# Node-major or graph-major operands of the gate products in a graph network block

**Profiler page.** One profiled execution on the slowest core, in us unless ns is written; L12 is line 12 of the kernel. 1 busy time (PEld: TensorE's weight loads), 2 busy tenths in 40 slices (PEclk: granted clock), 3 DMA queues, 4 the chain that ended last, 5 costly groups with the idle time before them and its releaser, 6 DMA issues.

```text
span 348.0 us, 6301 instructions
## 1 busy us (share of the span) xinstructions
PE 321.0 (92%) x2110; PEld 312.8 (90%) x2110; DVE 271.3 (78%) x713; ACT 225.3 (65%) x457; POOL 25.0 (7%) x34
## 2 busy tenths in 40 slices
PE   4987588989896999999999999999999999999993
PEld 4876577979895999999999999999999999999992
DVE  6599997868976688986798598877898688665365
ACT  1666786796585558785679658765879559537131
POOL 6100200200003000200020000200020000000000
PEclk9899999999998999999999999999999999999999
DMA  6990087090094101930075103830094100010001
GB/s 139 260 212 19 1 193 171 32 211 2 0 217 118 31 2 30 211 101 24 0 168 141 57 2 90 173 101 3 2 210 102 36 16 2 1 47 15 2 4 57
DMA packets 28835, 27.87 MB, mean 80 GB/s; under 512 B 2538, under 2 KB 20468, under 8 KB 28676
## 3 DMA queue, kind: packets, MB, share of 16 engines
q1 hardware_dynamic: 27848, 27.01, 33.8%
q0 software_dynamic: 96, 0.07, 0.5%
q10 hardware_dynamic: 860, 0.40, 0.4%
HBM read 23.27 MB, written 4.19 MB: 79 GB/s over the span
## 4 chain that ended last, share of the span: by engine, by line
PE 70%; issue 13%; SPq 4%; ACT 4%; DMA 3%; POOL 2%; DVE 2%; ACTq 0%; POOLq 0%; DVEq 0%
PE banks L1326 12%; PE banks L1327 11%; PE banks L1328 11%; PE banks L1193 9%; PE banks L1194 9%; PE banks L1195 9%; DMA hidden_bias<-in_L_gnn_b_hh 3%; PE banks L1319 3%; PE banks L1276 3%; SPq L298 2%; POOL rstd L373 1%; SPq L305 1%; PE banks L1248 1%; ACT x_norm L435 1%; PE banks L1299 1%
## 5 line engine op out<-in xcount | busy, mean ns | idle before, releaser
L1193 PE MATMUL banks<-a_hi,w_hi 128*128 128x248 f32 (+2 forms) x328 | 93.1, 284 | 6.8 <-DVE w_lo L943 4.2
L1194 PE MATMUL banks<-a_lo,w_hi 128*128 128x248 f32 (+2 forms) x328 | 91.1, 278 | 0.0
L1195 PE MATMUL banks<-a_hi,w_lo 128*128 128x248 f32 (+2 forms) x328 | 91.0, 278 | 0.0
L1193 PEld LDWEIGHTS banks<-a_hi,w_hi 128*128 128x128 f32 x328 | 61.9, 189 | 8.6 <-issue 6.7
L1194 PEld LDWEIGHTS banks<-a_lo,w_hi 128*128 128x128 f32 x328 | 61.9, 189 | 0.5
L1195 PEld LDWEIGHTS banks<-a_hi,w_lo 128*128 128x128 f32 x328 | 61.8, 188 | 0.0
L563 ACT ACTIVATE place<-banks 128x512 f32<-128x512 f32 (+1 forms) x33 | 19.0, 580 | 37.1 <-PE banks L1328 36.4
L890 DVE SCALAR_TENSOR_TENSOR place<-place,banks 128x256 f32<-128x256 f32 (+1 forms) x33 | 13.6, 412 | 31.0 <-ACT place L563 30.8
L558 ACT ACTIVATE banks<-gate_bias 128x512 f32<-128x512 f32 x64 | 35.2, 598 | 0.6 <-DVE place L896 0.5
L373 POOL TENSOR_TENSOR rstd<-var_eps,halves 128x8 f32<-128x8 f32 (+1 forms) x9 | 15.3, 1702 | 213.5 <-DVE var_eps L742 213.5
L1326 PE MATMUL banks<-w_hi,h_hi 128*128 128x384 f32 x64 | 27.3, 426 | 3.4 <-ACT banks L558 3.4
(11 more groups left out here) (154 smaller groups left out, 781.0 us busy)
## 6 DMA issues: line engine op xcount, KB each, us to landing
adj_in<-in_adj SPq DMA_DIRECT2D x64, 256.0 KB, 6.2
place<-in_x SPq DMA_DIRECT2D x32, 64.0 KB, 2.4
out<-x_slot SPq DMA_DIRECT2D x32, 64.0 KB
out<-place SPq DMA_DIRECT2D x30, 64.0 KB
x_slot<-in_x SPq DMA_DIRECT2D x28, 64.0 KB, 2.2
place<-in_L_gnn_conv_w SPq DMA_DIRECT2D x1, 1088.0 KB, 9.0
place<-in_L_gnn_w_ih SPq DMA_DIRECT2D x1, 384.0 KB, 7.8
x_slot<-in_x ACTq DMA_DIRECT2D x4, 64.0 KB, 2.4
```

Of the source, the lines that this page charges most:

```text
L1193: pe.matmul(out, w_hi[:, mat, :], hi, start=start, stop=False)
L1194: pe.matmul(out, w_hi[:, mat, :], lo, start=False, stop=False)
L1195: final = pe.matmul(out, w_lo[:, mat, :], hi, start=False, stop=stop)
```

**Timings so far.**

- time, median of 3 runs: 350.38 us (349.63 to 350.75)
- profiled execution: 349.96 us, span 348.0 us
- TensorE matmul busy: 321.0 us (92%)
- VectorE busy: 271.3 us (78%)
- ScalarE busy: 225.3 us (65%)
- mean granted clock of TensorE: 0.988
- a steady iteration, 159 to 197 us: matmul busy 37.99 of 38, VectorE 31.23, ScalarE 27.14
- 85 to 115 us: matmul busy 25.32 of 30, granted clock 0.94
- longest wait of TensorE: line 1326 for ScalarE's seed (line 558), 3.4 us, once

**Task.**

```python
h = jnp.maximum(_layernorm(x, axis=-1), 0.0)
x = x + _L0_gnn_ref(h, adj, ...)

def _L0_gnn_ref(x, mask, ...):
    xc = jnp.transpose(x, (0, 2, 1))
    h = jax.nn.relu(_bn(_conv1d(xc, conv1_w, 0), bn1_g, bn1_b, bn1_m, bn1_v))
    h = _bn(_conv1d(h, conv2_w, 8), bn2_g, bn2_b, bn2_m, bn2_v)      # 17 taps
    x_conv = jnp.transpose(jax.nn.relu(h + xc), (0, 2, 1))
    s = x @ w_se.T + b_se
    sq = jnp.sum(s * s, axis=-1)
    dist = sq[:, :, None] + sq[:, None, :] - 2.0 * jnp.einsum('bnd,bmd->bnm', s, s)
    A = jnp.exp(-dist) * mask
    msg = jax.nn.relu(x @ w_msg.T + b_msg)
    x_nmp = jnp.einsum('bnm,bmd->bnd', A, msg)
    gi = jnp.concatenate([x_conv, x_nmp], axis=-1) @ w_ih.T + b_ih
    gh = x @ w_hh.T + b_hh
    # r, z: sigmoid of gi + gh;  n = tanh(gi_n + r * gh_n)
    return (1.0 - z) * n + z * x
```

**Change tried.** The six data tiles are stored graph by graph, so that a graph's stationary operand is contiguous. For this the transposes write graph by graph; ScalarE takes `h_hi` and `h_g` from the bank as it is, and `h_f`, which VectorE's residual reads node by node, with the order turned (`h_flat` in place of `h_by_graph`). `conv1_out`, `conv_high` and `conv_low` turn the order in their access patterns. `h_low` reads `h_g` in place of `h_f`, and some waits follow from this. GpSimd issues the loads of the bias rows after the first pair's `norm_rstd`, and does pair 1's `norm_rstd` before the gate biases. In pair 0 and pair 1 some steps of ScalarE and VectorE change places.

```diff
+        def by_node(ap):
+            return ap.rearrange("p (b n) -> p n b", b=GB)
...
+            norm_rstd(0, 0, slice(0, GB))
+            norm_rstd(1, 0, slice(GB, PB))
             pool.dma_start(bias_row[:, 0:D], b_msg.partition_broadcast(N)).then_inc(bias_in, 16)
             pool.dma_start(bias_row[:, D:D + NSE], b_se.partition_broadcast(N)).then_inc(bias_in, 16)
-            norm_rstd(0, 0, slice(0, GB))
-            norm_rstd(1, 0, slice(GB, PB))
...
+            norm_rstd(2, 1, slice(0, PB))
             pool.wait_ge(gate_bias_in, 16 * 4)
...
-            for t in range(1, NP):
+            for t in range(2, NP):
                 norm_rstd(t + 1, t, slice(0, PB))
... ScalarE
             def x_normed(s, k):
...
+                wait(act, hlo_ready, 2 * (s - 1) + k + 1)
...
             def h_copies(t, k):
                 h_columns(t, k)
-                h_by_graph(t, k)
+                h_flat(t, k)
...
-                act.activation(h_f[p][:, half(k)], bank[B_F[k]][:, :], ACT.Relu).then_inc(hf_ready, 1)
-                act.activation(h_hi[p][:, half(k)], bank[B_F[k]][:, :], ACT.Relu).then_inc(hhi_ready, 1)
+                act.activation(h_hi[p][:, half(k)], bank[B_F[k]][:, :], ACT.Relu).then_inc(hhi_ready, 1)
+                act.activation(h_g[k], bank[B_F[k]][:, :], ACT.Relu).then_inc(hg_ready, 1)
...
-                act.activation(h_g[k].rearrange("p (b n) -> p b n", b=GB), by_graph(bank[B_F[k]]), ACT.Relu
-                               ).then_inc(hg_ready, 1)
+                act.activation(h_f[t % 2][:, half(k)].rearrange("p (n b) -> p n b", b=GB), by_node(bank[B_F[k]][:, :]), ACT.Relu
+                               ).then_inc(hf_ready, 1)
...
-                act.activation(a1_f[:, 0:4, k, blocks(0, VN)],
-                               conv1_bank(t, k)[:, :].rearrange("p (r w) -> p r w", r=4), ACT.Relu, ...
+                act.activation(a1_f[:, 0:4, k, blocks(0, VN)].rearrange("p r (v b) -> p r v b", b=GB),
+                               conv1_bank(t, k)[:, :].rearrange("p (b r v) -> p r v b", b=GB, r=4), ACT.Relu, ...
...
-                act.activation(conv_hi[:, half(k)], conv_f[:, half(k)], ACT.Relu).then_inc(convhi_ready, 1)
+                act.activation(conv_hi[:, half(k)].rearrange("p (b n) -> p b n", b=GB), by_graph(conv_f[:, half(k)]), ACT.Relu
+                               ).then_inc(convhi_ready, 1)
... ScalarE, pair 0: h_nodes(0, 1) comes behind h_nodes(0, 0), x_normed(2, k) around gates_rz(0, 2)
... ScalarE, pair 1: h_nodes(1, 1) comes behind a1_high_phases
... VectorE
-                dve.tensor_tensor(h_lo[p][:, half(k)], h_f[p][:, half(k)], h_hi[p][:, half(k)].bitcast(F32),
+                dve.tensor_tensor(h_lo[p][:, half(k)], h_g[k], h_hi[p][:, half(k)].bitcast(F32),
                                   ALU.subtract).then_inc(hlo_ready, 1)
...
-                dve.scalar_tensor_tensor(conv_lo[:, half(k)], conv_f[:, half(k)], 0.0,
-                                         conv_hi[:, half(k)].bitcast(F32), ALU.max, ALU.subtract
+                low, high = (ap[:, half(k)].rearrange("p (b n) -> p b n", b=GB) for ap in (conv_lo, conv_hi))
+                dve.scalar_tensor_tensor(low, by_graph(conv_f[:, half(k)]), 0.0, high.bitcast(F32), ALU.max, ALU.subtract
... VectorE, pair 1 (second_pair)
+                x_stats(3, 0)
+                x_stats(3, 1)
+                x_moments(4, 4 * PB, slice(0, PB))
                 conv_out(1, 1, 0)
                 conv_out(1, 1, 1)
                 conv_low(1, 0)
                 conv_low(1, 1)
-                x_stats(3, 0)
-                x_stats(3, 1)
-                x_moments(4, 4 * PB, slice(0, PB))
... TensorE
-                    tr = pe.transpose(by_graph(bank[B_F[k]])[:, b], x_norm[:, k * GB + b, :], ident[:, :])
+                    tr = pe.transpose(bank[B_F[k]][:, b * N:(b + 1) * N], x_norm[:, k * GB + b, :], ident[:, :])
...
                 if t > 0:
                     pe.wait_ge(hg_ready, 2 * t + k + 1)
+                    pe.wait_ge(hf_ready, 2 * t + k + 1)
...
-                    m = pe.matmul(by_graph(nmp_bank(t, k))[:, b], ms_b[:, k * GB + b, 0:D],
+                    m = pe.matmul(nmp_bank(t, k)[:, b * N:(b + 1) * N], ms_b[:, k * GB + b, 0:D],
...
-                high, low = by_graph(hi)[:, b], by_graph(lo)[:, b]
+                high, low = (part[:, b * N:(b + 1) * N] for part in (hi, lo))
```

More of the change, by code:

```diff
@@ L470, in h_columns, with h_flat @@
                 act.wait_ge(hT_done, 2 * t + k + 1)
+                act.activation(h_hi[p][:, half(k)], bank[B_F[k]][:, :], ACT.Relu).then_inc(hhi_ready, 1)
+                act.activation(h_g[k], bank[B_F[k]][:, :], ACT.Relu).then_inc(hg_ready, 1)
+            def h_flat(t, k):
+                act.wait_ge(hT_done, 2 * t + k + 1)
                 wait(act, h_added, 2 * (t - 1))
-                act.activation(h_f[p][:, half(k)], bank[B_F[k]][:, :], ACT.Relu).then_inc(hf_ready, 1)
-                act.activation(h_hi[p][:, half(k)], bank[B_F[k]][:, :], ACT.Relu).then_inc(hhi_ready, 1)
-            def h_by_graph(t, k):
-                act.wait_ge(hT_done, 2 * t + k + 1)
-                act.activation(h_g[k].rearrange("p (b n) -> p b n", b=GB), by_graph(bank[B_F[k]]), ACT.Relu
-                               ).then_inc(hg_ready, 1)
+                act.activation(h_f[t % 2][:, half(k)].rearrange("p (n b) -> p n b", b=GB), by_node(bank[B_F[k]][:, :]), ACT.Relu
+                               ).then_inc(hf_ready, 1)
             def conv1_out(t, k):
@@ L483, in conv1_out @@
                 wait(act, sums_ready, 4 * t)
-                act.activation(a1_f[:, 0:4, k, blocks(0, VN)],
-                               conv1_bank(t, k)[:, :].rearrange("p (r w) -> p r w", r=4), ACT.Relu, bias=bn_shift[:, 0:1], scale=bn_scale[:, 0:1]).then_inc(a1f_ready, 1)
+                act.activation(a1_f[:, 0:4, k, blocks(0, VN)].rearrange("p r (v b) -> p r v b", b=GB),
+                               conv1_bank(t, k)[:, :].rearrange("p (b r v) -> p r v b", b=GB, r=4), ACT.Relu, bias=bn_shift[:, 0:1], scale=bn_scale[:, 0:1]).then_inc(a1f_ready, 1)
             def a1_high_sums(t):
@@ L575, in first_pair @@
                 conv1_out(0, 0)
-                h_by_graph(0, 0)
+                h_flat(0, 0)
                 conv1_out(0, 1)
-                h_by_graph(0, 1)
+                h_flat(0, 1)
                 weights_high("g")
@@ L617, in first_pair @@
                 h_nodes(0, 0)
+                h_nodes(0, 1)
                 gates_rz(0, 0)
@@ L628, in first_pair @@
                 gate_n(0, 1)
-                h_nodes(0, 1)
                 edges(1, 0)
@@ L632, in first_pair @@
                 a1_high_sums(1)
+                x_normed(2, 0)
                 gates_rz(0, 2)
-                x_normed(2, 0)
+                x_normed(2, 1)
                 gate_n(0, 2)
                 nmp_high(1, 0)
-                x_normed(2, 1)
                 nmp_high(1, 1)
                 gates_rz(0, 3)
-                h_by_graph(2, 0)
-                h_by_graph(2, 1)
+                h_flat(2, 0)
+                h_flat(2, 1)
                 h_columns(2, 0)
@@ L668, in iteration @@
                 h_nodes(s, 0)
-                h_nodes(s, 1)
+                if s > 1:
+                    h_nodes(s, 1)
                 conv_high(s, 0)
@@ L674, in iteration @@
                     a1_high_phases(t)
+                if s == 1:
+                    h_nodes(s, 1)
                 if s + 2 < NP:
@@ L753, in h_low @@
                 p = t % 2
-                dve.wait_ge(hf_ready, 2 * t + k + 1)
+                dve.wait_ge(hg_ready, 2 * t + k + 1)
                 dve.wait_ge(hhi_ready, 2 * t + k + 1)
-                dve.tensor_tensor(h_lo[p][:, half(k)], h_f[p][:, half(k)], h_hi[p][:, half(k)].bitcast(F32),
+                dve.tensor_tensor(h_lo[p][:, half(k)], h_g[k], h_hi[p][:, half(k)].bitcast(F32),
                                   ALU.subtract).then_inc(hlo_ready, 1)
@@ L856, in residual @@
                 dve.wait_ge(t_ready, s + 1)
+                dve.wait_ge(hf_ready, 2 * s + 2)
                 if s == 0:
@@ L1364, in tap_transposes @@
                     pe.wait_ge(hlo_ready, c - 1)
-                    pe.wait_ge(hg_ready, c - 1)
+                    pe.wait_ge(hf_ready, c - 1)
                 elif c == 4:
@@ L1377, in gru_transposes @@
                 if i == 2:
-                    pe.wait_ge(hhi_ready, 4)
                     pe.wait_ge(hg_ready, 4)
+                    pe.wait_ge(hf_ready, 4)
                 natural = [hh_nat[:, gate, :] for gate in range(3)]
```

**Forecast.** TensorE was taken to bound the steady iterations, through the interval between matmul starts. Gains of 9.6 (pairs 2 to 5), 6.4 (pairs 6 and 7), 6.4 (pair 1) and 1.5 (first pair, bias rows) summed to 23.9, so 326.5 us, range 319 to 335.

**Outcome.** Faster: a run takes 6.0% less time than it did.

| | before | after |
|---|---|---|
| time, median | 350.56 us (349.63 to 351.92) | 329.72 us (329.01 to 330.44) |
| profiled execution, span | 349.96 us, 348.0 us | 330.44 us, 328.5 us |
| matmul busy, VectorE, ScalarE | 321.0, 271.3, 225.3 us | 291.2, 275.7, 232.3 us |

The ratio is 0.940 (95% interval 0.936 to 0.945). The four executions after took 329.0 us twice, at a mean granted clock of 0.990, and 330.4 us twice, at 0.984 and 0.985; the profiled one is of the longer two. Where the time went is read from the transposes that open each pair. Here are those rows of TensorE's timeline, first of the kernel before, then of the kernel after: start, length, line.

What follows compares the result with a forecast made beforehand.

Steps and rivals of the forecast that it cites:

- The main cause: Gate products on TensorE: the strided stationary load paces them at 0.235 us; stored by graph, some 0.176 us, 4.2 us a pair.
- the steady pairs, 2 to 5: Pairs 2 to 5: of TensorE's possible 4.2 us a pair, 2.4 us is kept, 9.6 us in sum.
- The limit that was named: Third unit's seeds wait for first unit's gates, behind ScalarE's x_norm; the first 36 products' 2.1 us mostly becomes waiting.
- the strided accesses moved to ScalarE and VectorE cost nothing: Strided accesses move to other operands of ScalarE and VectorE, whose instruction counts stay: no cost.
- pair 1 gains 6.4 us, 4 of them from its order: Pair 1: about 4 us from statistics taken before the outputs, plus 2.4 us as in the steady pairs.
- The 2.4 us of faster products: Pair 1: gate products gain 2.4 us, the same as in a pair from 2 to 5.
- the 4 us of the order: Pair 1: GpSimd's late rstd holds ScalarE's x_norm and gates; statistics taken before the outputs give about 4 us.
- start and first pair give 1.5 us: First pair, a chain of small steps, together with the bias rows: 1.5 us.
- pairs 6 and 7 give 6.4 us: Pairs 6 and 7: no later x_norm ahead of the gates, so about 3.2 us each, 6.4 us.
- The counter-case: Columns, not the load, set the interval; new waits return pair 1's gain: about 350 us; chances 0.03 same, 0.03 slower.

**Why the prediction held, and where its terms were off.**

The change took the kernel from 350.56 to 329.72 us; the forecast was 326.5 us, 319 to 335. The main cause of the gain is the one forecast: the load of a stationary operand of which every fourth element is taken is busy 330 ns and paced the gate products at 0.235 us; contiguous it is busy 190 ns, and the products start every 0.175 us (0.176 was forecast). With only these reads made contiguous, and nothing else changed, the kernel took 332.5 us, so this one line gives 18 of the 21 us by itself.

**That the steady pairs, 2 to 5, would keep 2.4 of 4.2 us: right in mechanism, mis-sized.** They kept 1.41 (38.04 to 36.63 us). The limit that was named is there: TensorE waits 1.4 us a pair for the third unit's seed, behind ScalarE's x_norm. A second wait, 1.0 to 1.1 us for the low part of the convolution, wasn't in the sum. The chain starts further up than the forecast had it, at VectorE's statistics of a later pair: with these moved ahead the pair took 35.07 us, while in two versions with x_norm moved behind the gates of units 0 and 1 it didn't get below 35.80 us.

**That the strided accesses moved to ScalarE and VectorE cost nothing: wrong.** This is the step that failed in kind. The high part of the convolution went from 0.624 to 1.126 us and the low part from 0.688 to 1.084 us, twice each in a pair, and they stand on the chain from the convolution's last product to the first gates. With these two reading their source as it lies, the pair was 35.65 us, which is the forecast gain of 2.4. (The kernel took 322.7 us; some of that is pair 1's clock, see below.) The prediction counted instructions where it should have looked for the memory that the step is in: the same turn of the order out of a PSUM bank took 622 ns, against 608 without it.

**That pair 1 gains 6.4 us, 4 of them from its order: wrong in size, by nearly all of it.** It gained 0.52 us. Two things were wrong in the sum. The 2.4 us of faster products were counted as in a steady pair, but TensorE waits in pair 1, and with the contiguous reads alone they all became waiting: the pair took 46.1 us in place of 45.7, and the wait for a seed went from 3.4 to 5.6 us. And the 4 us of the order were counted without what the order delays. The late rstd did hold the gates: with pair 1's statistics alone put back behind the outputs, the wait for a seed grew from 2.9 to 5.4 us. But taken before the convolution's outputs, the statistics hold these up instead, and a wait of 1.2 us for the low part comes in. (A wait of 1.4 us for the aggregate's low part, at the start of the pair, stays in either order.) Undoing the order cost 1.6 us by the medians (331.35 us, intervals that just meet) and 0.4 us in the profiled pair. Part of what remained was lost to the clock: after the waits at 70 and 103 us it was granted at 0.50 and 0.58 for three microseconds. With the convolution's output written graph by graph and the statistics earlier in pairs 2 to 5 the kernel took 320.9 us; letting pair 1's gates go ahead of both statistics and x_norm as well took that to 316.4 us.

**That start and first pair give 1.5 us: far too little.** They gave 6.4: 2.7 at the start, where the loads of the bias rows no longer hold up the message weights (with these two loads put back alone: 332.6 us), and 3.6 in pair 0, of which the contiguous reads alone gave 2.9. The first pair was taken for a chain of small steps throughout; its last units of gates run on TensorE without gaps, and there the 0.06 us a product counts in full.

**That pairs 6 and 7 give 6.4 us: right**, 7.0.

The sum of the terms was 23.9 us, and 19.5 us came in the profiled executions: two terms that came out together about 10 us short, in pair 1 and in the steady pairs, met about 5.5 us more than forecast at the start, in pair 0 and in pairs 6 and 7. That the time lies near the middle is the main mechanism and luck together: with the two short terms as measured and the others as forecast, the sum would have been 14 us and the time 336.4 us, just outside the range.

**The counter-case**, that the columns themselves pace the gates, fell: with the same columns and only the loads made contiguous, products started every 0.175 us. The other suspicion that came up, VectorE's sum of work as the new bound, fell too: with the statistics of a later pair moved to where VectorE waits anyway, and no work taken away, the steady pair went from 36.63 to 35.07 us.

Not settled: the part of pair 1's loss that is the clock's alone. The waits before 72 us are the same in several of these kernels, but the granted clock after them was 0.50 in some profiles and 1.00 in others. With the convolution's parts read as they lie, TensorE waited 2.8 us for the seed, the clock stayed at 1.00 and the pair took 41.2 us in place of 45.2; how much of these 4.0 us is the reads' and how much the clock's no run tells.

**What to carry to other kernels.**

Before a layout is turned for one engine's sake, list every operation that will turn it back, and price each by the memory in which the step then lies: here a step of four fp32 elements in SBUF made an operation 1.8 times as long on ScalarE, 1.6 times on VectorE and 1.7 times as a weight load, and one in PSUM was nearly free (622 against 608 ns). When TensorE gets faster in a stage, follow the chain that frees its next bank: moving work out of that chain to where its engine waits gave 6 us here without removing an instruction. And a step taken early for one consumer delays what stood there before; the version that gained most put the consumer of the late result behind the gates.

**What the runs showed of the hardware.**

A load of 128 fp32 columns was busy 190 ns contiguous, 198 to 221 at a step of 2 elements, 256 at 3, 330 at 4 and 318 to 343 at 8. The cost grew with the step up to 4 elements, which are 16 bytes, and hardly beyond; only fp32 was measured, so elements and bytes aren't told apart. The Trainium skill, on the page "SBUF — State Buffer", section "Door 1: The DMA port swizzle", says that SBUF has lines of 16 bytes and that an access which comes to a new line pays; the five load times agree with that. The same place says that one can step by up to 4 fp32 elements for free; here a step of 4 cost 140 ns a load, so the measurement decides against that figure.

A hidden load is free up to some length: products of 384 columns started every 0.175 us with loads of 190 ns and every 0.18 with 256, and every 0.235 and 0.245 with loads of 330 and 341 ns. The Trainium skill, "TensorE: Matmul & The Clock Gate", section "Back-to-back issue gap", says that the spacing in a stream of loads and matmuls is set by both; the traces agree.

ScalarE paid for a step on either side: 1.126 us with the source read at a step of 4 elements, 1.135 us with the result written at a step of 128, and 0.626 us with neither, on 512 columns in SBUF. Out of a PSUM bank it took 0.608 us as the bank lies, 0.622 at a step of 4 elements and 0.625 at a step of 128.

In the version of 320.9 us, after a wait of 2.82 us in pair 1, TensorE started gate products every 0.32 us at a granted clock of 0.51 (1.2 of 2.4 GHz) for three microseconds, and every 0.175 us after that. So a stall can cost more than its own length, but it doesn't always: with the convolution's parts read as they lie, a wait of 2.8 us at the same place left the clock at 1.00.
